# Eight cores, four fused vision layers: new orders for the attentions and adder layers, another bias table path

**Profiler page.** The page is one execution under the profiler, slowest core; times in us unless marked ns, Lnnn a source line. Parts: engine busy times, 40 slices in busy tenths (PEclk is TensorE's granted clock), DMA queues, the critical chain, the costliest instruction groups (busy, mean ns, idle before and its releaser), DMA issues.

```text
span 167.8 us, 3285 instructions; the slowest of 8 cores (165.6 to 167.8 us)
## 1 busy us (share of the span) xinstructions
PE 154.7 (92%) x1292; PEld 101.8 (61%) x1292; DVE 129.1 (77%) x320; ACT 97.7 (58%) x207; POOL 22.9 (14%) x45
## 2 busy tenths in 40 slices
PE   6997889869899999999999998899999997999983
PEld 2475766328587888855545543467665654768941
DVE  1783589997968999966689996599999986234772
ACT  4663587554215143533279995799999974440260
POOL 4349117140000004000000000000000004500000
PEclk9999999987999999999999999879999999999999
DMA  4603599500000000000000000000000000000001
GB/s 100 160 15 63 122 218 217 199 0 6 0 4 0 0 0 4 0 0 0 4 2 0 0 4 0 0 0 4 2 0 0 4 0 2 0 4 0 0 0 63
DMA packets 2995, 5.01 MB, mean 30 GB/s; under 512 B 1442, under 2 KB 2148, under 8 KB 2980
## 3 DMA queue, kind: packets, MB, share of 16 engines
q1 hardware_dynamic: 2208, 4.24, 10.5%
q10 hardware_dynamic: 772, 0.56, 1.3%
HBM read 4.48 MB, written 0.32 MB: 29 GB/s over the span
## 4 chain that ended last, share of the span: by engine, by line
PE 69%; DVE 20%; ACT 3%; issue 3%; DMA 2%; ACTq 1%; POOL 0%; DVEq 0%; POOLq 0%
PE PB L1186 18%; PE PB L1177 14%; DVE conv L797 6%; PE PB L1153 4%; PE PB L988 4%; PE PB L1307 3%; DVE top L742 2%; PE PB L1077 2%; DMA bias_rows<-postab 2%; PE PB L999 2%; PE PB L1050 2%; PE PB L1218 2%; DVE mag L697 2%; PE PB L1348 2%; PE PB L1379 1%
## 5 line engine op out<-in xcount | busy, mean ns | idle before, releaser
L861 DVE TENSOR_SCALAR prob<-t,adder_pack 128x512 f32<-128x512 f32 (+1 forms) x86 | 33.1, 460 | 0.4 <-PE PB L1186 0.3
L1186 PE MATMUL PB<-products,adder_pack 128*32 128x512 f32 x104 | 30.7, 620 | 0.4 <-ACT products L567 0.4
L1186 PE MATMUL PB<-prob,adder_pack 128*32 128x512 f32 x152 | 31.0, 624 | 0.0
L567 ACT ACTIVATE products<-PB,n3a 128x512 f32<-128x512 f32 x52 | 30.2, 821 | 0.5 <-DVE t L913 0.5
L1177 PE MATMUL PB<-prob,adder_pack 128*32 128x512 f32 (+1 forms) x110 | 20.7, 561 | 0.0
L1186 PEld LDWEIGHTS PB<-prob,adder_pack 128*32 128x32 f32 x152 | 14.4, 113 | 8.6 <-DVE prob L861 4.5
L1177 PE MATMUL PB<-products,adder_pack 128*32 128x512 f32 (+1 forms) x66 | 19.2, 554 | 0.0
L567 ACT ACTIVATE products<-t2p,n2a 128x512 f32<-128x512 f32 x27 | 16.7, 721 | 3.0 <-issue 3.0
L861 DVE TENSOR_SCALAR prob<-t2p,adder_pack 128x512 f32<-128x512 f32 x45 | 17.9, 477 | 0.1
L1153 PE MATMUL PB<-x2p,ffw 128*128 128x256 f32 x72 | 17.4, 382 | 0.0
L988 PE MATMUL PB<-zeros 128*128 128x512 bf16 x45 | 14.0, 447 | 1.3 <-POOL zeros L373 1.3
(11 more groups left out here) (277 smaller groups left out, 264.1 us busy)
## 6 DMA issues: line engine op xcount, KB each, us to landing
ffw<-in_dw SPq DMA_DIRECT2D x2, 576.0 KB, 9.0
late_pack<-in_late SPq DMA_DIRECT2D x1, 864.0 KB, 13.2
ffn_pack<-in_ffn SPq DMA_DIRECT2D x1, 594.0 KB, 8.4
adder_pack<-in_adder SPq DMA_DIRECT2D x1, 407.5 KB, 12.1
attn_pack<-in_attn SPq DMA_DIRECT2D x1, 386.0 KB, 7.1
bias_rows<-in_mask ACTq DMA_DIRECT2D x1, 320.0 KB, 6.7
x_raw<-in_x SPq DMA_DIRECT2D x2, 128.0 KB, 2.6
out<-result SPq DMA_DIRECT2D x2, 128.0 KB, 1.9
```

Of the source, the lines that this page charges most:

```text
L567: act.activation(slot[:, 0:PX] if len(src.shape) == 2 else slot, src, ACT.Abs, bias=bias, scale=0.5).then_inc(unit_act, 1)
L861: dve.tensor_scalar(slot[:, 0:PX] if len(src.shape) == 2 and src.shape[-1] == PX else slot, src, w, None, ALU.max).then_inc(unit_dve, 1)
L1186: ins = mm(PB[P1 * j:P1 * j + P1, 3], sel32[:, P1 - 1 - u % P1:2 * P1 - 1 - u % P1], slot, start=False, stop=False, tile_position=(0, P1 * ...
```

**Old kernel.**

| what | before |
|---|---|
| device time, median of 3 runs | 171.23 us (170.79 to 171.29) |
| the profiled execution, its own time | 169.72 us |
| its span on the slowest core | 167.8 us |
| TensorE (PE) busy | 154.7 us, 92% |
| VectorE (DVE) busy | 129.1 us, 77% |
| ScalarE (ACT) busy | 97.7 us, 58% |
| GpSimd (POOL) busy | 22.9 us, 14% |
| chain that ended last, by engine | PE 69%, DVE 20%, ACT 3%, issue 3%, DMA 2% |

**Reference program.**

```python
# L0: local taps, then window attention (8x8 windows, 16 heads of 8), softmax over the HEADS (axis=1)
x = x + dwconv3x3(x, lpu_w)
q, k, v = split_heads(windows(roll(x)) @ qkv_w.T)
attn = einsum("bhid,bhjd->bhij", norm(q), norm(k)) * exp(min(logits_scale, log 100))
tbl  = hard_swish(table @ cpb_w1.T) @ cpb_w2.T          # 225 relative positions x 16 heads
attn = attn + 16 * sigmoid(tbl[rpi])                     # bias of each key/query pair
attn = softmax(attn + mask, axis=1)
x = rs1 * x + layernorm(out_proj(attn @ v))
h = pw1(x); h = h + dwconv3x3(h, dw_w); h = sr_scale * relu(h) ** 2 + sr_bias
x = rs2 * x + layernorm(pw2(h))
# L1: three times a shift convolution (weights rounded to powers of two) and an adder layer
adder(x, w)[o] = -sum_i |x[i] - w[o, i]|                 # 1x1, 3x3 and 1x1, each with batch norm
# L2: channel attention from two small projections, then a 3x3 convolution, batch norm, relu
# L3: q, k, v = 1x1 convolutions; softmax(q.T k / sqrt(C)) over 256 pixels; x + Wo (v attn.T) + bo
```

**Modification.** The change touches the order of nearly every stage and the form of the bias table:

- The hard-swish table (`gate`) is expanded to `spans` by ScalarE (5 of 8 parts) and GpSimd (3); eight small products make the table with its rows already laid out as (row, x), it goes to DRAM once, and one transfer reads it back in pairs of rows (`pos_rows`, 128 partitions, overlapping rows of 2 KB). The products with `pos_keys` use 64 rows each; the mask has products of its own in bf16 (`mask_b`, widened by GpSimd).
- Image 0's local taps now run on VectorE and image 1's on TensorE, between the small products. ScalarE squares queries and keys straight from PSUM; norms are handled for each image by itself.
- `normalise(1)` stands behind the first maxima; `exponents()` is split in `magnitudes()` (in the preamble) and the rest (ahead of `signs()`).
- At the adder layers the second layer norm of image 1 is started inside the first layer's sums, one copy of sums goes to ScalarE, `shift_second(0)` is split around `first_layer(1)`.
- In L3 the value products stand behind the score products, their copies are ScalarE's, and the row maxima are taken for each half by itself.

```diff
+AHEAD, SHIFT_AHEAD = 4, 2
 SECOND = (0, 2, 3, 1)
-BIASES_FIRST = 3
+SPANS_ACT = 5
...
+        pos_keys, pos_rows = sb("pos_keys", [C, PAIR]), sb("pos_rows", [C, WS, NH // 2, WS])
+        mask_b = sb("mask_b", [C, 2 * PAIR + NH * WT], BF16)
+        mask_keys, mask_rows = mask_b[:, 0:2 * PAIR].rearrange("k (p m) -> k p m", p=2), mask_b[:, 2 * PAIR:2 * PAIR + NH * WT]
...
-        def spread_table(eng, y):
-
-            return eng.dma_start(posraw[y * WS:y * WS + WS, :].rearrange("p (h n) -> p h n", h=NH), postab[:, :, (WS - 1 - y) * WS:(WS - 1 - y) * WS + WT])
+        def expand(eng, lo, hi):
+
+            base = gate[:, :]
+            return eng(spans[:, lo:hi], bass.AP(base.tensor, base.offset + lo, [list(base.ap[0]), [1, hi - lo], [1, WS], [SIDE, SIDE]]))
+
+        def spread_table(eng):
+
+            base, n = postab[0], NH // 2 * WS
+            rows_of = bass.AP(base.tensor, base.offset, [[SIDE * n, 2 * WS], [n, WS], [1, WS * n]])
+            return eng.dma_start(pos_rows[:].rearrange("k y h x -> k (y h x)"), rows_of)
...
             sp.wait_ge(tab_act, 1)
-            sp.dma_start(postab.rearrange("k h n -> h k n"), tabs[:, :].rearrange("h (k n) -> h k n", k=WS)).then_inc(tab_out, 16)
+            sp.dma_start(postab.rearrange("s p n -> p s n"), ptab[:, :].rearrange("p (s n) -> p s n", s=2)).then_inc(tab_out, 16)
             sp.wait_ge(tab_out, 16)
-            for y in range(0, WS, 2):
-                spread_table(sp, y).then_inc(pos_in, 16)
-            sp.wait_ge(pos_in, 16 * WS)
+            spread_table(sp).then_inc(pos_in, 16)
+            sp.wait_ge(pos_in, 16)
             taps_of = dram["dw"].rearrange("(m n) -> m n", m=len(DENSE[0]))
...
+            pool.memset(mask_b[:, :], 0.0).then_inc(zeroed, 1)
+            for t in (seltz, x2p):
+                pool.memset(t[:], 0.0).then_inc(zeroed, 1)
             pool.wait_ge(early_in, 16)
-            pool.tensor_copy(ident_b[:, :], ident).then_inc(ident_pool, 1)
-            pool.tensor_scalar(bias_keys[0:WT].rearrange("k p (w i) -> k (p w) i", w=2), ident[0:WT, 0:WT].unsqueeze(1).to_broadcast([WT, 4, WT]), 16.0, None, ALU.mult).then_inc(ident_pool, 1)
+            pool.tensor_copy(ident_b[:, :], ident).then_inc(pad_pool, 1)
+            pool.wait_ge(x_in[0], 16)
+            pool.wait_ge(zeroed, 1)
+            pool.tensor_copy(inside(xp, 0), rows(x_raw[:, 0])).then_inc(pad_pool, 1)
+            pool.wait_ge(pad_pool, 2)
             pool.wait_ge(gate_dve, 1)
-            pool.memset(vbd[:], 0.0).then_inc(zeroed, 1)
+            expand(pool.tensor_copy, SPANS_ACT, WS).then_inc(spans_pool, 1)
+            for t in (vbd, hid, a1x, t2p):
+                pool.memset(t[:], 0.0).then_inc(zeroed, 1)
+            pool.wait_ge(mask_in, 16)
+            pool.wait_ge(zeroed, 13)
+            pool.tensor_copy(mask_b[0:C - WT, :], mask_raw).then_inc(mask_pool, 1)
+            pool.wait_ge(mask_pool, 1)
             for b in range(B):
                 if b == 0:
+                    pool.wait_ge(x1_dve, 1)
+                else:
                     pool.wait_ge(x1_act, 2)
-                else:
-                    pool.wait_ge(x1_dve, 1)
                 for p in range(2):
                     pool.tensor_copy(xw[:, b, p].rearrange("p (w y x) -> p w y x", w=2, y=WS), window_pair(b, p)).then_inc(xw_pool, 1)
             pool.wait_ge(attn_in, 16)
             pool.wait_ge(ls_act, 1)
             pool.tensor_scalar(maskl, headmask, lscale, None, ALU.mult).then_inc(maskl_pool, 1)
...
+            act.wait_ge(gate_dve, 1)
+            expand(act.copy, 0, SPANS_ACT).then_inc(spans_act, 1)
             act.wait_ge(tab_pe, 1)
-            got = PB[0:NH, 3, 0:CPB]
-            shifts = bass.AP(got.tensor, got.offset, [list(got.ap[0]), [1, WS], [SIDE, SIDE], [1, WS]])
-            act.activation(tabs[:, :].rearrange("h (k r x) -> h k r x", k=WS, x=WS)[:, ::-1], shifts, ACT.Sigmoid).then_inc(tab_act, 1)
+            act.activation(ptab[:, :], PB[0:WS * SIDE, 3, 0:NH * WS], ACT.Sigmoid).then_inc(tab_act, 1)
             act.wait_ge(zeroed, 6)
             act.activation(bn_sd, par[:, COL["v"]:COL["v"] + BNS], ACT.Sqrt, bias=eps_bn).then_inc(sd_act, 1)
...
+            def squares(b):
+                act.wait_ge(qk_pe, b + 1)
+                act.activation(qk_sq[:, b], PB[:, 4 + 3 * b], ACT.Square).then_inc(sq_act, 1)
+
+            def deviations(b):
+                act.wait_ge(nrm_pe, b + 1)
+                act.activation(rnorm[:, b], PB[:, 6, C + C * b:2 * C + C * b], ACT.Sqrt).then_inc(nrm_act, 1)
+
+            squares(0)
             act.wait_ge(lpu_pe, 1)
-            act.copy(x1[:, 0, 0:PX], PB[:, 0, 0:PX]).then_inc(x1_act, 1)
-            act.copy(x1[:, 0, PX:PX + SHIFT], PB[:, 0, 0:SHIFT]).then_inc(x1_act, 1)
-            act.wait_ge(tab_out, 16)
-            for y in range(1, WS, 2):
-                spread_table(act, y).then_inc(pos_in, 16)
-
-            for b in range(B):
-                act.wait_ge(qk_dve, b + 1)
-                act.activation(qk_sq[:, b], qk_raw[:, b], ACT.Square).then_inc(sq_act, 1)
-            act.wait_ge(nrm_pe, B)
-            act.activation(rnorm[:].rearrange("p b n -> p (b n)"), PB[:, 7, 0:B * C], ACT.Sqrt).then_inc(nrm_act, 1)
+            act.copy(x1[:, 1, 0:PX], PB[:, 7, 0:PX]).then_inc(x1_act, 1)
+            act.copy(x1[:, 1, PX:PX + SHIFT], PB[:, 7, 0:SHIFT]).then_inc(x1_act, 1)
+            deviations(0)
+            squares(1)
...
-            act.wait_ge(zeroed, 7)
+            act.wait_ge(maskl_pool, 1)
+            half_masks(0)
+            deviations(1)
+            act.activation(junk, junk, ACT.Exp)
+            act.wait_ge(zeroed, 10)
             act.wait_ge(v_pe, B)
             values(0)
             values(1)
-            act.activation(junk, junk, ACT.Exp)
-            act.wait_ge(maskl_pool, 1)
-            half_masks(0)
             half_masks(1)
             act.wait_ge(x1_dve, 1)
             residual(0)
...
+            summed(act, 1, 0)
+            act.copy(parts[:, 0], bank(0, 3)[:, 0:PX]).then_inc(parts_act, 1)
...
-                act.wait_ge(low3_dve, b + 1)
                 for h in range(2):
-                    act.activation(pix[:, b, h], PB[:, 4 * b + 1, PX * h:PX * h + PX], ACT.Exp, bias=low3[:, b, h:h + 1], accum_out=sum4[:, b, h:h + 1]).then_inc(exp3_act, 1)
+                    act.wait_ge(low3_dve, 2 * b + h + 1)
+                    act.activation(pix[:, b, h], pixel_scores(b, h), ACT.Exp, bias=low3[:, b, h:h + 1], accum_out=sum4[:, b, h:h + 1]).then_inc(exp3_act, 1)
+            for b in range(B):
+                act.wait_ge(vw_pe, b + 1)
+                act.copy(vw[:, b].rearrange("p h c -> p (h c)"), value_rows(b)).then_inc(vw_act, 1)
...
+            dve.wait_ge(attn_in, 16)
+            magnitudes()
+            raw_products(0)
+            norms(0)
+            raw_products(1)
             normalise(0)
             dve.wait_ge(maskl_pool, 1)
             dve.wait_ge(qn_dve, 1)
             for h in range(2, HG):
                 dve.tensor_scalar(qbd[:, 0, h], qn[:, 0], maskl[:, h:h + 1], None, ALU.mult).then_inc(qbd_dve, 1)
-            normalise(1)
-
-            def exponents():
-
-                own.link(dve.tensor_scalar(mag[:, :].bitcast(I32), raw.bitcast(I32), 0x7FFFFFFF, None, ALU.bitwise_and))
-                own.link(dve.tensor_scalar(mag[:, :], mag[:, :], 1e-8, None, ALU.add))
-                own.link(dve.tensor_scalar(exp2[:, :].bitcast(I32), mag[:, :].bitcast(I32), 0x7F800000, None, ALU.bitwise_and))
-                own.link(dve.scalar_tensor_tensor(up[:, :], exp2[:, :], ROOT2, mag[:, :], ALU.mult, ALU.is_lt))
-                own.mark(dve.scalar_tensor_tensor(up[:, :], up[:, :], 1.0, exp2[:, :], ALU.add, ALU.mult))
+            norms(1)
...
             maximum(0, 0)
             maximum(0, 1)
-            exponents()
+            normalise(1)
...
             depthwise(0, range(DEPTH_CUTS[1], TAPS))
             depthwise(1, range(0, LATE_CUTS[0]))
+            exponents()
             signs()
             halves()
...
             batch_norms()
             conv_points()
-            first_sums(0)
             norm2(1)
             norm2_end(1)
...
-                dve.wait_ge(vw_pe, b + 1)
-                dve.tensor_copy(vw[:, b].rearrange("p h c -> p (h c)"), PB[:, 4 * b + 3, 0:2 * C]).then_inc(vw_dve, 1)
-            for b in range(B):
-                dve.wait_ge(score3_pe, b + 1)
-                dve.tensor_reduce(low3[:, b], PB[:, 4 * b + 1].rearrange("p (h n) -> p h n", h=2), AX.X, ALU.max, negate=True).then_inc(low3_dve, 1)
+            for b in range(B):
+                for h in range(2):
+                    dve.wait_ge(score3_pe, 2 * b + h + 1)
+                    dve.tensor_reduce(low3[:, b, h:h + 1], pixel_scores(b, h), AX.X, ALU.max, negate=True).then_inc(low3_dve, 1)
...
+            def biases(b, some):
+
                 for p in range(2):
```

(149 more changed lines are left out.)

227 lines of the change are left out of this document (109 added, 118 removed).

**Forecast.** TensorE carried 69% of the chain and VectorE 20%, with the change acting mostly where one waits for something else. Terms -3.0 + 0.8 + 0.85 - 1.5 - 1.4 = -4.25 us gave 167.0 us, range 164.6 to 169.4 us.

**Effect.** New time over old: 0.9896, so faster.

The changed kernel takes 169.15 us (median of 20 runs, 168.37 to 171.67), the kernel before 171.22 us (median of 20, 170.59 to 173.34). The ratio is 0.9896, with a 95% interval of 0.9874 to 0.9919: 2.07 us less, inside the forecast range but only half of the 4.25 us forecast. Ratios here leave out runs over 1.5% above the fastest of their kernel, which are 6 of the 20 after and 1 of the 20 before, while medians are of all runs.

A forecast was written before the change was run, and what follows sets the result against it.

The forecast's parts named there:

- preamble: Start to the end of the first scores: one table transfer for eight, score(0) ending near 20.5 us, 3.0 us less.
- attention: First attention, behind score(0): exponents leave VectorE's chain, but ScalarE's exponentials come 3 us later; the stage gives back 0.8 us.
- exponents' remaining operations: Two operations on exponents left on VectorE's chain, ahead of the adder layers, costing 0.85 us there.
- adder layers: x3 of image 1 about 1.1 us sooner, the split shift product saving more: 1.5 us less in all.
- last attention: Value products no longer between score products, first exponential after half a maximum: 1.4 us less.
- The way to a slower time: GpSimd's mask copy stalls VectorE's magnitudes, norms late, TensorE waits behind value copies, adder layers return nothing: 172.0 us; slower 0.06.

**Why the prediction had the direction right and the gain twice too large.**

The forecast was 167.0 us, a sum of five terms: preamble -3.0, attention +0.8, exponents' remaining operations +0.85, adder layers -1.5, last attention -1.4 us. Measured were 169.15 us against 171.22 us, 2.07 us less.

The main cause of the measured gain is the last attention, which is 1.24 us shorter: with its old order alone put back the kernel took 170.19 us, and that stretch 12.19 instead of 10.95 us. All other parts together are left with 0.9 us, the small difference of large terms. The first maxima start sooner (25.28 to 23.38 us on the two cores compared). VectorE, on most cores of the kernel before stopped for 1.1 to 2.1 us behind a wide product of GpSimd in the attention, is no longer stopped there. Against that, the new order of the attention adds 2.8 us on a core that was not stopped. The adder layers give nothing. How the 0.9 us divides among these rests on traces; no run undid one of them alone.

- **Preamble: mechanism right, term mis-sized, -1.9 instead of -3.0 us.** One transfer of the table in place of eight does leave the chain. The step that failed put the keys of image 0 at 17.5 us, half of the biases behind them, and the end of the first scores at 20.5 us. On a core of the changed kernel without delays the keys are ready at 18.05 us. TensorE is still at the first half of biases and mask until 18.46 us, then has the other half (1.06 + 0.54 us), the head norms of image 1 (0.43 us), which had not been counted, and the scores (1.12 us), without a gap: they end at 21.5 us. VectorE then ends the norms of image 1 (0.95 + 0.23 us), not counted either, before the first maxima at 21.96 us. The -1.9 us is of the slowest pair of cores. By the mean of cores of the same kind the first maxima come 1.4 us sooner without the late start (23.42 to 22.07 us) and 1.6 us with it (25.07 to 23.47 us).
- **Attention: +0.72 us for +0.8, the size right only for cores that were stopped before.** As forecast, the exponentials wait on ScalarE, behind value copies, the half masks of image 1 (1.58 us), the residuals (0.97 us) and a small scaling. With the exponentials moved ahead of the last two, the second maxima came 0.65 us sooner. Where VectorE's work on the exponents was hardly held up before (0.58 us for its first operation) the way between the maxima took 7.16 us, now 9.97 us. With the other stretches such a core is 1.2 us longer in all, 164.2 us before and 165.4 us now. The metric doesn't see these cores.
- **Exponents' remaining operations: sign wrong on the slowest cores, -0.40 us for +0.85.** Their cost is there: 32.09 us against 31.46 us on a core of before that was not stopped, +0.63 us. What was missed is TensorE's clock: on the compared core of before its mean granted clock from 34 to 50 us was 0.89, on the core after 1.00, and that gives about 1.0 us back.
- **Adder layers: wrong, +0.18 us for -1.5.** With their old order alone put back the kernel took 168.9 us, no more than with the new one (169.15 us). The failed step is that the input of image 1 would come about 1.1 us sooner and the split shift product would save more. The input comes 0.56 us sooner, and TensorE, busy without a gap from there on, has no use for it. The folding products (0.40 us) were moved out of an idle gap into that closed stretch, the split product is the same work in two places, and with fillers on the chain the last stretch takes 0.25 us more. I took the wait for VectorE for what limits the layers, when TensorE's queue behind it was closed.
- **Last attention: mechanism right, -1.24 us for -1.4**, by the run told above.
- **The stretch behind the adder layers' second part, +0.31 us where nothing was forecast**, is the compared core's: its mean granted clock was 0.96 from 107 to 154 us, 0.76 in the first 7 us of it. On a core whose clock was 1.00 there the changed kernel takes 45.53 us, no more than the kernel before (45.54 to 45.56 us).
- **The way to a slower time** (GpSimd's wide copy of the mask stalls VectorE's magnitudes, 172.0 us) came in its first step only. One operation took 1.22 instead of 0.29 us on all eight cores, and the norms behind it still waited 0.27 us for ScalarE, so nothing was late. What cost time was GpSimd's wide product of weights, on one core of eight in the profile: the clip of the norms took 2.62 instead of 0.23 us, and the core ended at 168.7 us. With that product held back until the clip was done all four runs took 168.90 to 169.05 us. How many of the longer runs (9 of 20) come from this stall stays open.

The terms were also measured from the wrong place. The profile of before that I read had no core with the late start; it took 169.72 us, less than each of the 20 runs timed beside the change (170.59 us at least). Its slowest core has its first maxima at 23.5 us; that of the second profile, whose time of 171.45 us is near the median, at 25.3 us.

By the Trainium skill, page "SBUF — State Buffer", section "SBUF: two separate sides", the port pair that VectorE and GpSimd share is an exclusive lock: of a GpSimd operation and a VectorE operation in a two-port mode, or with two SBUF inputs, whichever starts first has it for its whole instruction and the other is blocked. The traces agree: 0.23 us became 2.62 us and ended with GpSimd's 2.61 us product. The first maxima, which read PSUM, ran beside such a product for 2.2 us on a core of the kernel before (it started at 23.21 us, they at 23.07 us) and took 2.35 us, no longer than elsewhere.

**What to carry to other kernels.**

- Before counting an earlier operand as a gain, look at the engine that uses it: if its queue is closed from there on, the gain ends there, and work moved out of an idle gap into that stretch is added in full. That a part is worth nothing was seen here only when it was undone alone.
- Where the metric is the slowest core, read the milestones of every core, not of one. Here the change made the fastest cores 1.2 us longer (164.2 to 165.4 us) and the slowest core 2.3 us shorter (169.5 to 167.2 us), and only the second counts. In 9 of 20 runs one core was stopped after all (168.7 to 169.9 us), and most of the gain was gone: a median hides that, the list of runs doesn't.
- A wide GpSimd operation on SBUF is best put beside VectorE work that reads PSUM, behind a semaphore that guarantees it. With GpSimd's first product held back in the kernel before, the second fell on two VectorE products, and the kernel took 172.14 us instead of 171.32 us.

**What the runs showed of the hardware that was not expected.**

- TensorE reaches its full rate late on some cores, in either kernel. On core 3 of the changed kernel it works without a gap from 1.31 to 14 us, yet there and on core 1 the eight products at 6.3 us take 3.73 to 3.78 us instead of 1.97 to 2.00 us, while the granted clock of the stretch from 2 to 10 us is given as 1.00. The next six products of the same line take 1.54 us there (from 11.61 us on) and on core 2, which has no such delay (from 10.32 us on). The first maxima come 1.4 us later by it in the kernel after and 1.6 us later before (means of the cores of each kind). It was on two to six of the eight cores in seven of the eight profiled executions (on none in the first one of before), and in six of these seven the slowest core was one of them. The Trainium skill, page "TensorE: Matmul & The Clock Gate", section "What's actually happening", has a throttled and a full state of the clock (1.2 and 2.4 GHz); that this is the throttled one is inferred from durations near twice as long, not shown by the clock of the records.
- A stop of VectorE can cost more than its length. In the two profiles of the kernel before, 13 of the 16 cores were stopped in the attention. On nine of these, with 9.07 to 9.27 us between the maxima, the mean granted clock of TensorE from 34 to 50 us was 0.89 and the way to the next milestone took 32.0 to 32.5 us; on the other four (8.25 to 9.08 us) it was 1.00 and 31.4 to 31.5 us, as on the cores not stopped. So the loss came with the longest stops only, and with one of 9.08 us it did not come.
- GpSimd's product met different operations on different cores. In the second profile of the kernel before it was the first operation on the magnitudes on core 7, and the fourth, which reads two tiles in SBUF, on core 5 (both took 2.73 us), since the product started at another time behind the first maxima on each core.
- Where GpSimd's product met two products of VectorE, both engines lost time. With GpSimd's first product held back in the kernel before, VectorE's two products took 4.78 instead of 2.36 us and GpSimd's one 3.48 instead of 2.62 us, on all eight cores within 0.01 us. A reciprocal of VectorE that began beside GpSimd's first product took 0.94 us, as elsewhere.
